# A bounds check in a row scatter, in place of spare rows for the slots that are not kept

**Profile.** How to read it: one execution, slowest core, us unless ns; L and a number is a source line. 1 busy time by engine, 2 the same in 40 slices (tenths; PEclk the granted TensorE clock), 3 DMA queues, 4 the chain that set the end, 5 groups by cost and what they waited for, 6 DMA issues and landing times.

```text
span 6997.6 us, 171749 instructions
## 1 busy us (share of the span) xinstructions
PE 4899.1 (70%) x30025; PEld 3680.5 (53%) x30026; DVE 4682.9 (67%) x20790; ACT 1962.3 (28%) x5229; POOL 4926.6 (70%) x10449
## 2 busy tenths in 40 slices
PE   6444667777644666666666666666888888888887
PEld 2333444444543444444544444444767777767775
DVE  5777888888743653333333333335999999999997
ACT  4000000000000332222222222223555555555555
POOL 1677777777777367777777777775777777777775
PEclk9555555555555777877777777777898888888888
DMA  8333333333432134333333333334333333333333
GB/s 273 62 56 59 55 57 58 56 59 56 77 62 54 48 102 144 117 116 114 110 111 111 110 111 111 111 111 132 94 93 95 94 94 94 94 95 94 94 95 93
DMA packets 1146494, 659.83 MB, mean 94 GB/s; under 512 B 795651, under 2 KB 1047124, under 8 KB 1145572
## 3 DMA queue, kind: packets, MB, share of 16 engines
q1 hardware_dynamic: 1006804, 412.21, 24.2%
q0 software_dynamic: 137728, 243.98, 12.2%
q10 hardware_dynamic: 1888, 2.83, 0.2%
HBM read 360.75 MB, written 311.42 MB: 96 GB/s over the span
## 4 chain that ended last, share of the span: by engine, by line
POOL 19%; issue 18%; PE 11%; DVE 6%; DMA 3%; ACT 2%; POOLq 1%; DVEq 1%; ACTq 0%; SPq 0%
POOL rows_by_src L829 10%; PE banks L1359 5%; DMA rows_by_src<-ring 3%; PE banks L1405 2%; DVE wide L1977 2%; DVE wide L1982 1%; POOL ring L890 1%; DVE ring L1988 1%; POOL ring L874 1%; POOL ring L871 1%; ACT ring L1054 1%; POOL ring L869 1%; ACT ring L1047 1%; POOL ring L863 1%; POOL ring L882 1%
## 5 line engine op out<-in xcount | busy, mean ns | idle before, releaser
L829 POOL DMA_INDIRECT rows_by_src<-ring x1760 | 1693.9, 962 | 556.4 <-issue 492.1
L801 POOL DMA_INDIRECT wide<-msg_table,ring x1664 | 1584.4, 952 | 675.3 <-issue 491.4
L1359 PE MATMUL banks<-wide,ring 128*128 x3520 | 1265.2, 487 | 474.4 <-ACT ring L1047 396.5
L1273 PE MATMUL banks<-wide,ring 128*128 x3520 | 860.2, 426 | 513.1 <-DMA wide<-msg_table,ring 272.3
L1359 PEld LDWEIGHTS banks<-wide,ring 128*128 128x128 f32 x3520 | 735.8, 259 | 739.6 <-issue 687.2
L1273 PEld LDWEIGHTS banks<-wide,ring 128*128 128x128 f32 x3520 | 784.2, 328 | 592.5 <-issue 591.9
L1054 ACT COPY ring<-banks 128x416 f32<-128x416 f32 x880 | 402.5, 510 | 1426.5 <-PE banks L1360 1426.5
L1942 DVE COPY ring<-ring 128x4 f32<-128x4 f32 x440 | 80.5, 183 | 1036.8 <-DMA rows_by_src<-ring 1036.6
L1726 DVE TENSOR_TENSOR acc<-acc,banks 128x64 f32 x1760 | 389.1, 221 | 500.4 <-PE banks L1273 285.4
L1405 PE MATMUL banks<-wide,ring 128*128 x5328 | 717.3, 260 | 0.0
L1405 PEld LDWEIGHTS banks<-wide,ring 128*128 128x128 bf16 x5328 | 541.6, 107 | 121.1 <-issue 0.3
(11 more groups left out here) (329 smaller groups left out, 9788.3 us busy)
## 6 DMA issues: line engine op xcount, KB each, us to landing
wide<-rows_by_src SPq DMA_DIRECT2D x1776, 105.0 KB, 2.0
ring<-attr_turned SPq DMA_DIRECT2D x440, 128.0 KB, 2.3
attr_turned<-ring SPq DMA_DIRECT2D x416, 96.0 KB
rows_by_src<-ring POOLq DMA_INDIRECT x1760
wide<-msg_table,ring POOLq DMA_INDIRECT x1664
ring<-attr_by_dst SPq DMA_DIRECT2D x208, 64.0 KB
attr_turned<-ring SPq DMA_DIRECT2D x208, 64.0 KB
attr_by_dst<-in_edge_attr_dram SPq DMA_DIRECT2D x1, 13281.2 KB
```

The costliest lines, as they stand in the source:

```text
L801: g.indirect_dma_start(out=A_g[:, b * GV + u, :], out_offset=None, in_=table[:, :], in_offset=bass.IndirectOffsetOnAxis(ap=A_idx[:, b * GV ...
L829: g.indirect_dma_start(out=rows_d[:, :], out_offset=bass.IndirectOffsetOnAxis(ap=B_pos[:, s, u:u + 1], axis=0), in_=B_row[:, s, u, :], in_ ...
L1273: last = mm(bank[s][:, u * HID:(u + 1) * HID], A_D[:, s, u, :], A_g[:, ds(r[u], 1), :].rearrange("p a k -> p (a k)"), start=True, stop=True)
L1359: mm(b, B_DT[:, t, u, :], qh[:, w, :].rearrange("p a k -> p (a k)"), start=True, stop=False)
```

**Timings so far.**

- median of 3 runs: 6986.52 us
- lowest and highest: 6983.6, 6999.38 us
- the profiled execution: its time, its span: 6999.38 us, 6997.6 us
- busy, share of the span: PE / PEld / DVE / ACT / POOL: 70% / 53% / 67% / 28% / 70%
- mean granted TensorE clock: 0.725
- the stage of the scatters: 2570 to 4806 us of the span

**Reference program.**

```python
x = x + ggnn(relu(layernorm(x)), src, dst, edge_type_8)
h = relu(layernorm(x))
# second layer: x is h, edge_idx = stack([src, dst])
lin_x  = x @ W_lin.T + b_lin
feat   = concatenate([x[src], edge_weights, x[dst]], axis=1)
hh     = relu(feat @ W_att1.T + b_att1)
scores = (hh @ W_att2.T + b_att2)[:, 0]
e      = exp(scores - segment_max(scores, src)[src])
alpha  = e / segment_sum(e, src)[src]
msg    = segment_sum(alpha[:, None] * lin_x[dst], src)
...
```

**Change tried.** The places of slots that are not kept were `SLOTS + 128 * (visit mod 16) + partition`, a row of their own in a spare area of 16 * 128 rows; now they are `2**20`, beyond the table, and each scatter is given a bound, `SLOTS - 1`, with the setting that an index beyond it is no error, so that its row is not written. The spare area and the tile `aside` with its two preparing operations are gone. On VectorE the place of a kept slot is found by adding and subtracting `BIG`, in two operations for each group of visits where there were three (every place is below 2**18, so the numbers stay exact in f32).

```diff
+BIG = float(1 << 20)
...
-        rows_d = dram("rows_by_src", [SLOTS + BODY * P, ROW])
+        rows_d = dram("rows_by_src", [SLOTS, ROW])
...
-        aside = sb("aside", [P, NS, GV])
...
-        rows_t = rows_d[0:SLOTS, :].rearrange("(t p) k -> t p k", p=P)
+        rows_t = rows_d.rearrange("(t p) k -> t p k", p=P)
...
                         g.indirect_dma_start(
                             out=rows_d[:, :], out_offset=bass.IndirectOffsetOnAxis(ap=B_pos[:, s, u:u + 1], axis=0),
-                            in_=B_row[:, s, u, :], in_offset=None).then_inc(b_sc[s], 16)
+                            in_=B_row[:, s, u, :], in_offset=None, bounds_check=SLOTS - 1, oob_is_err=False).then_inc(b_sc[s], 16)
...
-                ch.body(i, (4 + GV) * NS)
+                ch.body(i, (3 + GV) * NS)
...
-                    ch.link(v.tensor_tensor(B_sh[:, s, :], B_rec[:, s, :, 1], aside[:, s, :], ALU.subtract))
-                    ch.link(v.tensor_tensor(B_sh[:, s, :], B_sh[:, s, :], B_in[:, s, :], ALU.mult))
+                    ch.link(v.scalar_tensor_tensor(B_sh[:, s, :], B_rec[:, s, :, 1], -BIG, B_in[:, s, :], ALU.add, ALU.mult))
                     if not first(i):
                         dve.wait_ge(b_sc[s], 16 * GV * i)
                     v.tensor_copy(B_row[:, s, :, ROW_SRC], B_rec[:, s, :, 0]).then_inc(b_pos, 1)
-                    v.tensor_tensor(B_pos[:, s, :], B_sh[:, s, :], aside[:, s, :], ALU.add).then_inc(b_pos, 1)
+                    v.tensor_scalar(B_pos[:, s, :], B_sh[:, s, :], BIG, None, ALU.add).then_inc(b_pos, 1)
...
-            ch.link(v.tensor_scalar(aside[:, :, :], iota_p[:, 0:BODY].rearrange("p (s u) -> p s u", s=NS), float(P), float(SLOTS), ALU.mult, ALU.add))
-            ch.link(v.tensor_scalar(aside[:, :, :], aside[:, :, :], pcol[:, :], None, ALU.add))
```

**Forecast.** GpSimd was taken to bound the scatter stage; with the bound at +0 and about 1 us saved on the two preparing operations, 6986.5 - 1 = 6985 us, range 6920 to 7080.

**Effect.** New time over old: 1.0063, so slower.

The kernel after takes 7031.92 us (median of 4 runs, 7029.48 to 7036.77) against 6985.6 us before: a ratio of 1.0063, with a 95% interval of 1.0045 to 1.0081. The change costs 46 us. A profile is of one execution, which can lie off the median of its kernel: the profiled one before took 6999.38 us and the one after 7037.61, so the two profiles differ by 38 us where the medians differ by 46.

What follows compares the result with a forecast made beforehand.

Steps and rivals of the forecast that it cites:

- no change: Whole kernel: likeliest case 6985 us, the scatter's cost staying within 8 ns; chance 0.42 of within 0.2%.
- a scatter 50 ns longer: Scatter stage: a checking path costs 50 ns more per scatter, +88 us, 7074 us; slower by over 0.2% had chance 0.30.
- GpSimd bounds the scatter stage: Scatter stage: GpSimd issues a scatter every 1.27 us, 0.96 busy and 0.30 idle, 1760 of them, 2250 us against 2236.
- each 10 ns costs 18 us: Scatter stage: each 10 ns more in a scatter, over 1760 scatters, costs 18 us, 0.25%.
- sum of 2250 us: Scatter stage: 1760 scatters as 1693.9 us busy plus 556.4 idle, against the stage's 2236 us.
- A bound adds nothing inside the scatter: Inside each scatter: the 128 comparisons may be made anyway, +0, the likeliest case.
- Sequencer work hides behind the scatter: GpSimd's scatter stage: a register move for the bound hides behind the 0.96 us scatter, leaving the gap at 0.30 us.
- Leaving out rows might save up to 93 us: Scatter stage: left-out rows, 5.5%, are not prepared, at most -93 us, 6893 us; faster by over 0.2% had chance 0.28.
- VectorE's operation is off the path: Scatter stage: VectorE loses one operation of about 0.16 us per 440 groups, gaining nothing, as it waits 1036.6 us for scatters.

**Why the prediction of no change was wrong.**

**Main cause.** The 46 us are two costs of like size. The bound makes a scatter 10 to 13 ns longer, 1760 times: put into the kernel before alone, it cost 22 us (7009.82 against 6987.82). And by taking 14 instructions out of VectorE's program the change moved the code of the last stage, which costs some 24 us: with 14 memsets put back ahead of that code the changed kernel took 7007.67 us instead of 7031.92, and with the same 14 behind it 7038.01. The forecast was no change, 6985 us, with each of the two costs put at nothing. Its range, 6920 to 7080 us, holds the 7031.92, but the upper end was made for a scatter 50 ns longer, and half of the loss came from a cause that it does not contain, so that is luck.

**GpSimd bounds the scatter stage: right.** One scatter of 0.96 us and a gap of 0.30, 1760 times; the stage grew with the scatter, its last one starting 16.1 us later, close to 1760 x 10 ns = 17.6. The count that each 10 ns costs 18 us was right as well. (The forecast's sum of 2250 us for a stage of 2236 is too long because 13 of its 556 us of idle time lie ahead of the first scatter.)

**A bound adds nothing inside the scatter: this step failed.** The comparisons were taken as made anyway, +0. The bound adds 10 ns to each (972 against 963 ns in the median), and it does so with no row out of bounds. From the first scatter's start to the last's, the stage took 15 to 17 us more with the bound alone or in the change than in the profile before. That profile is the longest of its kind. The four traces without a bound have the scatter at 959 to 962 ns in the mean and the stage at 2227 to 2236 us, and the six with one at 973 to 976 ns and 2251 to 2256 us: in the mean 12.6 ns and 21 us more, nearly all of the 22. Whether these nanoseconds are the comparison or the reading of the bound's register was not separated.

**Sequencer work hides behind the scatter: right.** A move of 29 ns came with each scatter, 51 us in all, and the gap stayed at 0.30 us.

**Leaving out rows might save up to 93 us: nothing of it shows.** The kernel before was run with a bound that leaves out the 5.5% of spare rows (233.30 MB moved in place of 243.98) and with one that leaves out none: 7008.41 and 7009.82 us. The scatter took 973 and 972 ns, so its time does not fall with the rows that it drops.

**VectorE's operation is off the path: right where it stood, but the second step that failed.** The wait of VectorE in the stage grew from 1036.6 to 1138.2 us, so the saved work bought nothing there. What was missed is the sum's silent assumption that a stage with unchanged code keeps its time: that term was put at nothing without a reason, and it measured some 24 us. The last stage has VectorE busy 93% of the time, and the chain from the shift to the loss is this:

- The start of VectorE's operations moves by a tenth of a microsecond at certain places of the loop. From the timeline, as means over the turns: from the start of the large comparison (L1988 before, L1985 after) to that of the next accumulation 0.74 us before and 0.60 after in the first group of the turn, and 0.74 before and 0.83 after in the last. With the 14 memsets ahead of the code the two are 0.74 and 0.74, the pattern of before; with the memsets behind it, 0.60 and 0.83, that of after.
- What the first group gains, it waits away: VectorE's idle time before its next comparison, for GpSimd's key difference, grows from 0.07 to 0.26 us.
- In the last group the delay puts the scan of four numbers just behind the start of GpSimd's multiplication instead of just ahead of it, and the scan is held until that is over: 0.58 us in the mean in place of 0.23, and over 0.4 us in 71 turns of 74 where it was in 4.
- A turn thus takes 27.73 us in the mean where it took 27.40 in the kernel before, and 74 turns make 25 us, as the stage's reads show it (2044.7 against 2021.1). The executions of the scan are 26.4 us longer together. That the stretched scans make the whole loss follows from these sizes; no run took them away alone.

In no trace of any of these kernels did a scan that started after the multiplication end sooner than 0.02 us behind it. The Trainium skill, "SBUF — State Buffer", section "SBUF: two separate sides", says that a VectorE operation with two inputs in SBUF and a GpSimd operation that reads SBUF contend for a pair of ports that the two engines share, and that whichever starts first has it "for the whole instruction". The trace agrees: a start 0.02 us behind cost 0.4 us, one 0.06 us ahead cost nothing. By its starts the line lies some 0.03 us ahead: the four scans that start less than that ahead of the multiplication are held too.

**Why the place of the code matters is shown in part.** In the kernel before, code 256 instructions further on cost nothing (6985.68 against 6987.46 us), 242 further on, which is 14 back from 256, cost the change's amount (7012.71), and 50 further on cost 9 us (6994.1). So the results fit an effect that repeats with 256 instructions. A repeat at 128 would give the same two results and was not tried; one at 64 or less would have made 50 and 242, which lie 3 x 64 apart, cost the same. Where the 9 us with 50 lie is not known. The Trainium skill, "Advanced Engine Details and Errata", section "ISA Cache", says that an engine's instructions are kept in lines of 256. The runs agree with a period of 256. That the loop's instructions are fetched anew in each turn, which would be an easy reading of it, the traces speak against. The DMA view has two queues of kind "instruction". In the kernel after they move 17 packets from 4836 to 4950 us, where the last stage starts:

```profile
q8 instruction: 6, 0.10, 0.4%
q14 instruction: 11, 0.09, 0.3%
```

From 4950 to 6850 us, while the loop runs, the same view has one queue alone:

```profile
q1 hardware_dynamic: 236183, 176.45, 36.8%
```

It is so in the traces of all ten kernels, with the code at either place. What in the place moves the operations by a tenth of a microsecond stays open.

**Rivals that fell.** The placing of the data: with the former layout put back the changed kernel took 7033.99 us. TensorE's clock: over 2000 us of the last stage the granted clock was 0.88 before and 0.85 after, and a stage at 0.94, with the code 256 instructions on, was shorter by 10 us. But executions with the same mean clock keep the difference: the kernel before took 6983.88 us at 0.722 and 6984.5 at 0.720, the one with its code 242 instructions on 7008.78 at 0.722, the changed one 7036.77 at 0.719 and, with the 14 memsets ahead, 7007.67 at 0.720. The later start of the stage: the bound alone brings that, and there the scans stayed at 229 ns in the mean, where the change has 291.

**What to carry to other kernels.**

Where one engine issues a fixed-cost operation thousands of times and bounds a stage, any option put on that operation has to be priced in nanoseconds: here a bound added 10 to 13 ns, some 1%, and the rows that it let drop gave nothing back. Before a saving off the critical path is called harmless, look at whether the traces differ in stages with the same code; if they do, sort the operations by their place in the loop's turn, since a mean hides one operation that is stretched in each turn. And when taking instructions out makes an untouched stage slower, put as many idle ones back ahead of it, and once behind it: if only the first restores the time, the code's place was the cause, and the edit itself may still be worth having.

**What of the hardware was not expected.**

- A bound on an indirect scatter of 128 rows adds 10 to 13 ns to some 960, with no row or with 5.5% of the rows beyond it.
- The place of VectorE's code moved a tight loop by 24 to 27 us in 2021 (1.2% to 1.3%), and a repeat at 256 fits it: +242 instructions 7012.71 us, +256 6985.68, +50 6994.1. No packet of an instruction queue moved while the loop ran.
- A VectorE scan of 128x4 numbers, 0.22 us alone, takes 0.62 us when it starts 0.02 us behind a GpSimd multiplication of 0.62, and 0.22 when it starts 0.06 ahead of it.
